# The lower triangle of the last batch: 16-bit planes through the DMA transpose instead of TensorE transposes

### Which function is being tuned?

```python
h = relu(layernorm(x))
z_l, z_g, v = h @ W_lang.T, h @ W_grav.T, h @ W_V.T
zn  = z_l / norm(z_l)
A_l = max(zn @ zn.T, 0) * not_eye
A_g = exp(-max(|z_g,i - z_g,j|^2, 0) / (2 * sigma^2)) * not_eye
K_l = A_l * adj / rowsum(A_l * adj);  K_g = A_g * adj / rowsum(A_g * adj)
K   = w_l * K_l + (1 - w_l) * K_g
out = x + (K @ v) @ W_O.T
```

### What does the change do?

The last batch makes its lower triangle in the manner of the others. Rows with an even number use `plane` and `planeT`; rows with an odd number use a second pair that lies in the weights of z_l and z_g, which are no longer read by then. The raw transposes are gone, `mask` reads merged rows in every batch, and all four free PSUM banks take products. The order around it: the queue issues the planes of rows 1 to 4 ahead of KT of row 0, and those of rows 5, 6 and 7 behind KT of rows 1, 2 and 3; adj rows 4 to 7 are loaded one for each step; GpSimd splits rows 4 to 7 ahead of clearing adj's diagonal of row 4.

```diff
+        def plane_turn(b, i):
+            return i % 2, 16 * nth(len(range(1 + (i + 1) % 2, T, 2)), b, (i - 1) // 2)
+        plane_of = {False: [plane] * 2, True: [plane] + [W[L][:, :, :, :].rearrange("p a c d -> p (a c d)").bitcast(U16)]}
+        planeT_of = {False: [planeT] * 2, True: [planeT] + [W[G][:, :, :, :].rearrange("p a c d -> p (a c d)").bitcast(U16)]}
...
@@ sync
                 def transpose_planes(i):
-                    if i > 1:
-                        sp.wait_ge(merged[G], nth(T - 1, b, i - 2))
+                    held = 2 if last else 1
+                    if i > held:
+                        sp.wait_ge(merged[G], nth(T - 1, b, i - held - 1))
                     sp.wait_ge(planes_ready, nth(T - 1, b, i - 1))
...
                 for i in range(AB, 2 * AB):
-                    if not last:
-                        transpose_planes(i - 1)
+                    transpose_planes(i - 1)
                     load_adj(b, i)
+                if last:
+                    for i in (3, 4):
+                        transpose_planes(i)
                 lag = KN if last else 2
                 for s in range(T + lag):
                     if s >= lag and last:
                         store(b, s - lag)
-                    if last:
-                        for i in {2: (4, 5), 3: (6,), 4: (7,)}.get(s, ()):
-                            load_adj(b, i)
                     if s < T:
                         transposes(s)
-                    if not last and 0 < s < T - 1:
+                    if not last and 0 < s < T - 1 or last and 0 < s < T - 3:
                         load_adj(b, s + 3)
+                    if last and 0 < s < T - 4:
+                        transpose_planes(s + 4)
@@ gpsimd
             def split_planes(b, m, i):
-                if i > 1:
-                    pool.wait_ge(plane_landed, 16 * nth(T - 1, b, i - 2))
+                held = 2 if last else 1
+                if i > held:
+                    turn, count = plane_turn(b, i - held)
+                    pool.wait_ge(plane_landed[turn], count)
...
                 for i in range(AB, T if last else T + AB):
-                    if not last and i < T:
+                    if i < T and not (last and i > 3):
                         for m in (L, G):
                             split_planes(b, m, i)
+                    if last and i == 4:
+                        for r in range(i, T):
+                            for m in (L, G):
+                                split_planes(b, m, r)
                     clear_diagonal(b, i)
@@ scalar
+                        if last and k in (T - 3, T - 2):
+                            merge_planes(b, k - (T - 3), 3)
...
-                    if kind == "off" and k in MERGE_AT and not last:
+                    if kind == "off" and k in MERGE_AT:
                         merge_planes(b, *MERGE_AT[k])
...
                     if s + 2 < T and last:
                         high_row(b, last, s + 2)
+                    if s + 4 < T and last:
+                        for m in (L, G):
+                            merge_planes(b, m, s + 4)
@@ vector, mask
-                if i > 0 and not last:
+                if i > 0:
                     dve.wait_ge(merged[m], nth(T - 1, b, i - 1))
...
-                for piece, (pm, pi, j, n) in enumerate(raw_pieces):
-                    if (pm, pi) == (m, i) and last:
-                        dve.wait_ge(raw_full, piece + 1)
-                        nc.vector.scalar_tensor_tensor(...)
@@ tensor
-                        if k == RAW1_AT and last_batch:
-                            raws(L, 1)
-                            raws(G, 1)
-                    if kind == "v" and k in late_v(last_batch):
-                        raws(late_v(last_batch)[k], 2)
...
-                        if s + ahead < T and last_batch:
-                            raws(L, s + ahead)
...
-                    if s + ahead < T and last_batch:
-                        raws(G, s + ahead)
                     if s > 0:
                         aggregate(s - 1)
```

More of the change, by code:

```diff
@@ L80, in ends_row @@
         return k == OFF - 1 or off_pieces[k + 1][1] != off_pieces[k][1]
[L83 to L88, removed]
     DG = 2 * T // HB
@@ L129, in z_behind @@
         return [2 * s + 1] if s < T - 1 else [ZT - 1] if s == T else []
-    RAW1_AT = 8
     MASK_AT = {5: (0, L), 7: (0, G), 9: (1, L), 11: (1, G)}
@@ L141, in gnn_kernel @@
     KT_DMA = 2 * 16
-    assert HALF == 2 and ZT == 2 * T and T % HB == 0 and RAW1_AT < OFF
+    assert HALF == 2 and ZT == 2 * T and T % HB == 0
     assert (len(order(False)) - T + ZT) % PM == 0 and (KC, T) == (4, 8)
@@ L154, in gnn_kernel @@
         bank = [ctx.enter_context(nc.psum_tensor(f"bank{i}", [P, BANK], F32)) for i in range(8)]
-        ring_bank, raw_bank, kv_bank = bank[0:PM], bank[PM:PM + 3], bank[PM + 3]
+        ring_bank, kv_bank = bank[0:PM], bank[PM + 3]
         colT_bank = kv_bank
-        product_banks = {False: [kv_bank] + raw_bank[::-1], True: [kv_bank, raw_bank[2]]}
+        product_banks = bank[:PM - 1:-1]
         ident = sb("ident", [P, P])
@@ L191, in gnn_kernel @@
         spare = sb("spare", [P, 1])
-        part = sb("part", [P, T, 2, 3])
+        part = sb("part", [P, T, 2, 2])
         deg = sb("deg", [P, 2, 2])
@@ L248, in gnn_kernel @@
         corner_done, exp_ready = sem("corner_done"), sem("exp_ready")
-        planes_ready, plane_landed = sem("planes_ready"), sem("plane_landed")
+        planes_ready, plane_landed = sem("planes_ready"), [sem(f"plane_landed{i}") for i in range(2)]
         plane_begun, merged = sem("plane_begun"), [sem(f"merged{m}") for m in (L, G)]
-        raw_full, raw_masked = sem("raw_full"), sem("raw_masked")
         wr_ready, lscaled, k_ready = sem("wr_ready"), sem("lscaled"), sem("k_ready")
@@ L327, in gnn_kernel, with product_bank @@
                       "h": (lo_ready["h"], 0), "z": (lo_ready["z"], 0)}
[L330 to L343, removed]
+        def product_bank(i):
+            return product_banks[i % len(product_banks)]
         def tri_at(m, i, j, n):
@@ L452, in transpose_planes @@
                 def transpose_planes(i):
-                    if i > 1:
-                        sp.wait_ge(merged[G], nth(T - 1, b, i - 2))
+                    held = 2 if last else 1
+                    if i > held:
+                        sp.wait_ge(merged[G], nth(T - 1, b, i - held - 1))
                     sp.wait_ge(planes_ready, nth(T - 1, b, i - 1))
                     sp.sem_inc(plane_begun, 1)
-                    sp.dma_start_transpose(planeT[:, 0:4 * i * P].rearrange("p (c n) -> p c n", n=P),
-                                           plane[:, 0:4 * i * P]).then_inc(plane_landed, 16)
+                    sp.dma_start_transpose(planeT_of[last][i % 2][:, 0:4 * i * P].rearrange("p (c n) -> p c n", n=P),
+                                           plane_of[last][i % 2][:, 0:4 * i * P]).then_inc(plane_landed[i % 2], 16)
                 for i in range(AB, 2 * AB):
-                    if not last:
-                        transpose_planes(i - 1)
+                    transpose_planes(i - 1)
                     load_adj(b, i)
+                if last:
+                    for i in (3, 4):
+                        transpose_planes(i)
                 lag = KN if last else 2
@@ L549, in split_planes @@
             def split_planes(b, m, i):
-                if i > 1:
-                    pool.wait_ge(plane_landed, 16 * nth(T - 1, b, i - 2))
+                last = b == B - 1
+                held = 2 if last else 1
+                if i > held:
+                    turn, count = plane_turn(b, i - held)
+                    pool.wait_ge(plane_landed[turn], count)
                 if m == L:
@@ L557, in split_planes @@
                 for j, n, words in column(m, i):
-                    ins = nc.gpsimd.tensor_copy(planes_of(plane, m, i)[:, :, j:j + n, :], words)
+                    ins = nc.gpsimd.tensor_copy(planes_of(plane_of[last][i % 2], m, i)[:, :, j:j + n, :], words)
                 if m == G:
@@ L568, in batch @@
                         layernorm(b + 1, i)
-                if not last:
-                    for m in (L, G):
-                        split_planes(b, m, 1)
+                for m in (L, G):
+                    split_planes(b, m, 1)
                 for i in range(AB, T if last else T + AB):
-                    if not last and i < T:
+                    if i < T and not (last and i > 3):
                         for m in (L, G):
                             split_planes(b, m, i)
+                    if last and i == 4:
+                        for r in range(i, T):
+                            for m in (L, G):
+                                split_planes(b, m, r)
                     clear_diagonal(b, i)
@@ L709, in merge_planes @@
             def merge_planes(b, m, i):
-                act.wait_ge(plane_landed, 16 * nth(T - 1, b, i - 1))
+                turn, count = plane_turn(b, i)
```

(26 more changed lines are left out.)

### What does the profiler show before the change?

One profiled execution on the slowest core, in us unless ns is written; L12 is line 12 of the kernel. 1 busy time (PEld: TensorE's weight loads), 2 busy tenths in 40 slices (PEclk: granted clock), 3 DMA queues, 4 the chain that ended last, 5 costly groups with the idle time before them and its releaser, 6 DMA issues.

```text
span 1265.6 us, 19921 instructions
## 1 busy us (share of the span) xinstructions
PE 1247.8 (99%) x7603; PEld 663.3 (52%) x7603; DVE 835.1 (66%) x2050; ACT 543.8 (43%) x801; POOL 282.7 (22%) x591
## 2 busy tenths in 40 slices
PE   7999999999999999999999999999999999999998
PEld 4465544655446554555446454465544655446653
DVE  5456876477755777467864677737876477753785
ACT  4335355344534445353462535525355254532331
POOL 3213231221403223031230313213221131400000
PEclk9999999999999999999999999999999999999999
DMA  6015388354874359652695528844488355970157
GB/s 249 1 34 105 88 185 185 106 113 98 187 178 114 92 103 209 161 115 63 141 205 159 100 63 169 198 122 104 84 177 197 97 108 99 200 180 24 50 107 193
DMA packets 335520, 163.33 MB, mean 129 GB/s; under 512 B 300608, under 2 KB 300608, under 8 KB 335424
## 3 DMA queue, kind: packets, MB, share of 16 engines
q1 hardware_dynamic: 335424, 162.05, 55.7%
HBM read 71.30 MB, written 16.78 MB: 70 GB/s over the span
## 4 chain that ended last, share of the span: by engine, by line
PE 89%; DVE 4%; ACT 2%; DMA 2%; issue 2%; POOL 0%; SPq 0%; POOLq 0%; ACTq 0%; DVEq 0%
PE bank L1014 65%; PE bank L1158 22%; PE bank L1060 1%; PE bank L1001 1%; ACT mask_l L716 1%; ACT mask_g L716 1%; PE bank L1129 0%; DMA tri<-in_L_gnn_W_O_dram 0%; DVE mask_g L863 0%; DMA hT<-kn 0%; DVE mask_g L852 0%; DVE zT L753 0%; DVE mask_l L852 0%; DMA adjm<-in_adj_dram 0%; DVE mask_l L863 0%
## 5 line engine op out<-in xcount | busy, mean ns | idle before, releaser
L1014 PE MATMUL bank<-zT 128*128 128x128 f16 (+3 forms) x3456 | 380.1, 272 | 1.3 <-ACT rows L666 1.3
L1014 PE MATMUL bank<-hT,W 128*128 128x512 f16 x1536 | 341.1, 379 | 0.0
L1014 PEld LDWEIGHTS bank<-zT 128*128 128x128 f16 x3456 | 258.2, 98 | 123.6 <-ACT rows L666 1.5
L1158 PE MATMUL bank<-v,KT 128*128 128x512 f16 x1152 | 256.2, 379 | 0.4 <-DMA KT<-rows 0.3
L1014 PEld LDWEIGHTS bank<-hT,W 128*128 128x128 f16 x1536 | 150.0, 98 | 179.5 <-issue 0.6
L558 POOL COPY plane<-tri 128x256 uint16<-128x256 uint16 (+3 forms) x182 | 144.3, 829 | 285.7 <-DMA planeT<-plane 218.8
L1158 PEld LDWEIGHTS bank<-v,KT 128*128 128x128 f16 x1152 | 112.4, 98 | 136.6 <-issue 2.0
L721 ACT ACTIVATE mask_l<-mask_l,wr 128x1024 f32<-128x1024 f32 x64 | 73.6, 1150 | 233.2 <-DVE wr L872 233.2
L1014 PE MATMUL bank<-W,hT 128*128 128x512 f16 x768 | 170.3, 379 | 0.0
L753 DVE TENSOR_TENSOR zT<-bank,zT 128x512 f16<-128x512 f32 x128 | 87.5, 688 | 94.6 <-ACT zT L587 94.5
L920 DVE SCALAR_TENSOR_TENSOR tri<-bank,col,rows 128x512 f32<-128x512 f32 (+3 forms) x160 | 92.9, 588 | 68.2 <-PE bank L1014 68.0
(11 more groups left out here) (109 smaller groups left out, 1051.8 us busy)
## 6 DMA issues: line engine op xcount, KB each, us to landing
adjm<-in_adj_dram SPq DMA_DIRECT2D x64, 512.0 KB, 3.9
xr<-in_x_dram SPq DMA_DIRECT2D x64, 256.0 KB, 2.9
out_dram<-xr SPq DMA_DIRECT2D x64, 256.0 KB, 2.4
KT<-in_x_dram SPq DMA_DIRECT2D x56, 256.0 KB, 3.4
v<-in_x_dram SPq DMA_DIRECT2D x4, 512.0 KB, 11.7
tri<-in_L_gnn_W_O_dram SPq DMA_DIRECT2D x1, 1024.0 KB, 5.6
tri<-in_L_gnn_W_V_dram SPq DMA_DIRECT2D x1, 1024.0 KB, 8.2
tri<-in_L_gnn_W_lang_dram SPq DMA_DIRECT2D x1, 1024.0 KB, 11.1
```

Of the source, the lines that this page charges most:

```text
L1014: last = nc.tensor.matmul(dst, lhs(pl), rhs(pr), start=at == 0, stop=at == n - 1)
L1158: last = nc.tensor.matmul(product_bank(i, last_batch)[:, :], KT_of[i % KN][:, pl, j, :], v[:, pr, j, :], start=at == 0, stop=at == T * len ...
```

### How fast was the old version?

| what | value |
|---|---|
| median of three runs | 1269.7 us |
| profiled execution, and its span | 1267.32 us, 1265.6 us |
| PE busy, share of the span | 1247.8 us, 99% |
| DVE, ACT, POOL busy | 835.1, 543.8, 282.7 us |
| one product row of `aggregate`, 24 matmuls (chain) | 5.18 us |
| scale of a row on ACT (L721), mean | 1.15 us |
| combine of a row on DVE (L877), mean | 1.36 us |
| output of a row on DVE (L987), mean | 0.75 us |
| POOL split pieces (L558), seven batches | 182, 144.3 us |

### What was expected?

It took the last batch to be bound by whatever delivers a row's KT last: the 8 us saved on TensorE are lost to the plane trip and about 4 more, giving 1273.5 us, range 1265 to 1281.

### Faster or slower?

The edit cost 0.67% of the run time.

The changed kernel takes 1276.74 us (median of four runs, 1275.45 to 1278.89); the kernel before, run beside it, 1268.28 us. The ratio is 1.0067 with a 95% interval of 1.0046 to 1.0087: 8.5 us slower.

What follows compares the result with a forecast made beforehand.

Steps and rivals of the forecast that it cites:

- the loop: Last batch: KT issue, planes, merge, scaling, combine, output, store and next KT wait in turn; 8.5 us a row against 5.18 of product.
- the credit: Last batch's TensorE: 56 raw transposes removed, 7.6 us, first product about 2 us earlier; stretch about 8 us shorter if nothing else waited.
- The walk along the KT issues: KT issues of rows 3, 4, 5 at about 1228, 1237, 1246; last product ends near 1267 to 1268, not 1262.3.
- the rival named as strongest: Last batch: planes of rows 5 to 7 land unnoticed, TensorE bound by products alone, about 1262 us; chance of faster 0.2.
- A plane transpose: On the one DMA queue: each plane transpose holds the queue for 3.64 us and lands after 5.5 us.
- the sum: Two rows of the last batch, added from KT issue through planes, merges, combine and output to store: about 17 us.
- the wait of mask 4: GpSimd clears adj's diagonal of row 4 only behind row 7's split, about 1221, holding mask 4 by some 2 us.

### Why was the prediction right about slower, and where its steps failed?

**The main cause.** In the last batch the delivery of KT, a round of VectorE, ScalarE and the one DMA queue, was as slow as TensorE with its transposes, and slower than TensorE without them. Taking the raw transposes off TensorE brought nothing: with them gone and nothing put in their place the kernel took 1269.52 us against 1268.46 us before. Putting the plane trip into that round cost its whole loss: with the trip the kernel took 1276.74 us, and the stretch from the last batch's late v products to the last output took 71.8 us instead of 62.8 us without the trip (62.3 us before). Counted from the first of these v products, KT of row 3 was issued 4.8 us later with the trip than without it (31.0 against 26.2 us), KT of row 4 8.5 us later (41.2 against 32.6), and KT of row 7 9.1 us later (59.8 against 50.7). So about half of the loss arose ahead of row 3, where VectorE was busy 25.85 us instead of 22.65 and waited 3.29 us for GpSimd, and most of the rest between rows 3 and 4, where row 7's planes held the queue for 5.55 us.

**Right: slower, by waits for the trip; the loop closed once.** The prediction said that the queue, the plane landing, the merges ahead of the scaling, and the output behind the combine form a loop that every row goes through, and that KT of rows 3, 4 and 5 would be issued at about 1228, 1237 and 1246. They were issued at 1230.36, 1240.53 and 1248.83. The whole loop was on the path only from KT of row 3 to KT of row 5, through row 7's planes; the planes of rows 5 and 6 had landed before their merges, and row 5's cost something only because row 7's split waited for them and held mask 4. With the plane transposes of rows 5 to 7 cut to 4 blocks each the kernel took 1273.03 us and the stretch 3.7 us less; with all work kept and three steps reordered (scaling ahead of merging, adj 7 ahead of row 7's planes, row 4's diagonal early) the stretch took 3.1 us less, though the time only 1.3 us; with both, 1272.22 us and 4.9 us less. Merging one tile instead of 5, 6 and 7 gained nothing (1279.03 us), since mask 7 then waited for adj 7 behind the same planes on the queue.

**Wrong: the credit.** The prediction counted 56 transposes x 0.136 = 7.6 us of TensorE, "all of it on the path", with the first product some 2 us earlier, and said that the stretch would end 8 us earlier if nothing else waited. The kernel without any trip shows that this was not on the path: 1269.52 us. Before, VectorE began the outputs of rows 0 to 3 at 1226.09, 1232.65, 1239.20 and 1245.76, 6.56 us apart, against 5.18 us for a product, so about 1.38 us a row stood free on TensorE, and the transposes filled it. The first and the last of these rows, and all that VectorE waited for between 1214.2 and 1246.5 us (total, times, longest):

```profile
1226.09 0.75 DVE L987 SCALAR_TENSOR_TENSOR xr<-bank,vun,xr 128x512 f32<-128x512 f32 x1
1245.76 0.74 DVE L987 SCALAR_TENSOR_TENSOR xr<-bank,vun,xr 128x512 f32<-128x512 f32 x1
DVE mask_l L877 <- ACT mask_l L721: 0.3, 1, 0.3
```

So VectorE's own work set that pace. TensorE's waits before (0.76, 1.19 and 0.92 us) were all for VectorE; the prediction had read waits for KT there too. Without the transposes TensorE waited 7.7 us in all, mostly for KT. The first product started 0.2 us earlier after the first v product, not 2: TensorE waited 2.54 us for VectorE's step on the last v product. By the run without a trip the rival named as strongest, that the planes land unnoticed and TensorE alone binds at 1262 us, could not have come true: 1269.52 us is what no trip at all gives. The walk along the KT issues did not use the credit, so the forecast survived the error.

**Mis-sized: the transposes.** A plane transpose was taken to hold the queue 3.64 us and to land after 5.5 us. Those are the figures of row 6's planes of batch 6; for row 7's the queue was held 4.18 us there, and the longest landing of that batch was 6.7 us. In the last batch the three held it 4.05, 4.63 and 5.55 us, and row 7's landed after 7.04 us (1233.76 to 1240.80), row 5's after 6.04 us. Two rows then took 1248.83 - 1230.36 = 18.5 us where the sum had 17; the landing alone is 1.5 us of that. The walk allowed 18 for them (1228 to 1246), one more than its own sum. The products ended at 1270.4 us, where 1267 to 1268 had been forecast. The time was put at 1273.5 us, 3.2 us under the measured 1276.74; the range held it. The loss itself, 8.5 us, is more than twice the 3.8 us that lay between the forecast and the 1269.7 us measured before.

**Left out: VectorE beside the splits.** The prediction had no term for it. Two VectorE operations beside the split of row 6's column took 0.79 and 0.83 us longer than before. VectorE had begun the first of them 0.38 us earlier and finished row 2's degrees 1.25 us later; the adj load that waits for these was issued at 1211.19 us instead of 1209.94. Row 5's planes follow that load on the queue at 1211.64, where the prediction had them at about 1210. KT of row 3, put at 1228, was issued 2.4 us later.

**Undersized, yet of little effect: the wait of mask 4.** The prediction had GpSimd hold mask 4 by some 2 us. It held it 3.29 us, but clearing that diagonal early shortened the stretch by only 1.6 us and the time not at all (1276.94 us): mask 4 then ran beside row 7's split, and its four operations took 4.1 us instead of 2.8.

**Open.** Of the trip's 9.0 us in the stretch, 4.1 remain with the short transposes and the new order together. Of these 2.8 us are there when KT of row 3 is issued (29.0 against 26.2 us without a trip), and up to then VectorE was busy 27.33 us instead of 22.65. That points to the splits beside VectorE, but no run here separated them from the planes of rows 1 to 4. A second queue for the planes was not tried.

### What carries over to other kernels?

Before moving work off the engine with the highest busy share, look at the stage itself: if another engine's round is longer than its own (6.56 us against 5.18 here), the work was filling a gap and its removal pays nothing. Run the kernel with the work simply left out; it prices the gain that a replacement at no cost would bring, before the replacement is written. When one in-order queue carries both the critical transfers and new ones, count for each new one how long it holds the queue, what stands behind it, and which step waits for its landing ahead of unrelated work.

### What did the runs show of the hardware?

VectorE and GpSimd slowed each other. These are VectorE's operations of the changed kernel beside a GpSimd split that ran from 1203.78 to 1209.14:

```profile
1203.88 2.02 DVE L877 TENSOR_TENSOR rows<-mask_l,rows 128x1024 f16<-128x1024 f32 x1 [1.12 <-ACT rows L708]
...
1206.76 1.78 DVE L858 SCALAR_TENSOR_TENSOR mask_l<-tri,adjm 128x768 f32<-128x768 f32 x1
```

Before, with GpSimd idle, the same two took 1.23 and 0.95 us:

```profile
1204.26 1.23 DVE L882 TENSOR_TENSOR rows<-mask_l,rows 128x1024 f16<-128x1024 f32 x1 [1.12 <-ACT rows L707]
...
1206.34 0.95 DVE L863 SCALAR_TENSOR_TENSOR mask_l<-tri,adjm 128x768 f32<-128x768 f32 x1
```

An operation reading PSUM did not stretch in that span (0.68 us). The Trainium skill, page "SBUF — State Buffer", section "SBUF: two separate sides", says that GpSimd instructions and VectorE operations with two SBUF inputs take turns on a shared port pair, each holding it for a whole instruction. The two slowed rows are of that kind, and agree; a short one of the same kind between them (mask_l<-mask_l,adjm, 128x256, at 1206.42) took 0.41 us and shows no wait.

TensorE's clock was lower in the stretches with its long waits. The windows of the changed kernel (busy times by engine, then granted clock, DMA share, GB/s) show it at full speed in the first stretch, below in the two with the waits of 6.86 and 3.62 us, and full again:

```profile
1199.40:1212.40 13.00, 10.48 (x51) 4.56 (x47) 11.69 (x26) 7.92 (x11) 6.35 (x8) 1.00 0.86 125
1212.40:1234.90 22.50, 15.71 (x72) 6.97 (x72) 17.87 (x44) 15.34 (x12) 6.30 (x10) 0.93 0.80 172
1234.90:1253.40 18.50, 13.96 (x48) 5.35 (x48) 13.37 (x31) 8.51 (x6) 0.58 (x2) 0.81 0.95 218
1253.40:1271.20 17.80, 15.86 (x72) 6.91 (x72) 5.22 (x7) 1.06 (x1) 0.00 (x0) 1.00 0.71 174
```

A mean of 0.81 is a mix of the 2.4 GHz level and the 1.2 GHz level. The product rows 3 and 4 took 7.11 and 6.85 us instead of 5.34. These 3.3 us are most of the gap between the 7.6 us of transposes that were gone and the 3.5 us by which TensorE's busy time fell. They cost this kernel nothing further, since row 5 still waited 0.86 us for its KT afterwards. The shorter wait of 2.54 us ahead of the first product lowered nothing here (rows 0 and 1 took 10.53 us together), but with row 4's diagonal cleared early a wait of 2.46 us was followed by 12.22 us for the same two rows, at a granted clock of 0.86. In the kernel with the three steps reordered, where no row behind row 4 waited any more, row 4's slow 6.68 us stood on the path: by its rows, 1.3 us of what its order had won.
